# Two attention stages with a ring of eight, three score banks and row sums by a product with ones

### Which function is being tuned?

```python
x = x + _L0_conv_ref(_gn(x), ...)          # group norm, attention with relative positions
t = _to_tokens(x)                          # 256 x 192
t = t + _L1_attn_ref(_ln_t(t), ...)        # layer norm, causal attention
t = t + _L1_ffn_ref(_ln_t(t), ...)         # layer norm, router, 8 experts, top 2

# inside either attention
qkv = x @ qkv_w + qkv_b
attn = softmax(q * scale @ k.T + bias_or_mask)
out = (attn @ v) @ proj_w + proj_b

# inside the experts
h = silu(x @ gate.T) * (x @ up.T) @ down.T
out = out + w[:, None] * h
```

### What does the change do?

`PT` becomes a ring of eight heads, and the second scores go through three banks (4, 5, 6) and not two. The maxima are taken by pairs of heads, and TensorE's order of the batches is written out. The row sums come from a second product of the exponentials with a tile of ones (`units`), 32 rows for each head, so they lie on the same partitions as the values; VectorE takes the reciprocal and multiplies for the first two batches, and for the last ScalarE forms the inverse as exp(-ln). The product is then projected without being turned, with a projection weight laid out by batches that holds the bias in the row of the ones. The transposes, their copies and the division after them are gone. Casts of ScalarE stand at other places, two of them in the expert stage, and GpSimd's subtractions wait until each layer norm is done.

```diff
+RING = 2 * BATCH
+ST_BANKS = (4, 5, 6)
...
-        wproj = [wlin[:, :, l * 4 * DIM + 3 * DIM:(l + 1) * 4 * DIM] for l in range(2)]
+        wproj = [place(P, NB, DIM) for l in range(2)]
...
-        PT = place(P, BATCH, 2 * TOKENS)
+        PT = place(P, RING, 2 * TOKENS)
...
+        units = sb("units", [P, VW])
...
@@ GpSimd @@
                 for m in range(PARTS):
                     lower(p, m)
+            pool.wait_ge(sem("L1_xn"), TC)
             lower(4, 0)
+            lower(4, 1)

             pool.wait_ge(sem("L1_QS"), 2)
-            for m in range(1, PARTS):
-                lower(4, m)
-            for p in (5, 6):
-                for m in range(PARTS):
-                    lower(p, m)
+            lower(4, 2)
+            for m in range(PARTS):
+                lower(5, m)
+            lower(6, 0)
+            lower(6, 1)
+            pool.wait_ge(sem("acc_set"), 1)
+            lower(6, 2)
...
@@ ScalarE @@
+                if l == 1:
+                    upper(4, 2)
...
-                    if h >= BATCH:
-                        act.wait_ge(sem(L + "PV"), b)
-                    a.activation(PT[:, h % BATCH, 0:n], PS[:, 4 + h % 2, 0:n], ACT.Exp).then_inc(sem(L + "PT"), 1)
-                    if h % BATCH == BATCH - 1:
-                        for p, m in ((((2, 0), (2, 1)), ((2, 2), (3, 0)), ((3, 1), (3, 2))),
-                                     (((5, 2),), ((6, 0),), ((6, 1),)))[l][b]:
-                            upper(p, m)
-                act.wait_ge(sem(L + "OT_ps"), 1)
-                a.copy(OT[0:HALF, :, :], PS[0:HALF, 2, :].rearrange("p (c n) -> p c n", c=2)).then_inc(sem(L + "OT"), 1)
-                if l == 1:
-                    act.wait_ge(sem("L1_PV"), NB)
-                places = (((4, 0), (4, 1), (4, 2)), ((6, 2), (7, 0), (7, 1), (7, 2)))[l]
-                for p, m in places[0:2]:
-                    upper(p, m)
+                    if h >= RING:
+                        act.wait_ge(sem(L + "PV"), b - 1)
+                    a.activation(PT[:, h % RING, 0:n], PS[:, ST_BANKS[h % 3], 0:n], ACT.Exp).then_inc(sem(L + "PT"), 1)
+                    for p, m in ({7: ((2, 0), (2, 1)), 9: ((2, 2), (3, 0)), 11: ((3, 1),)}, {3: ((5, 2),), 7: ((6, 0),), 9: ((6, 1),)})[l].get(h, ()):
+                        upper(p, m)
+
+                act.wait_ge(sem(L + "last_sums"), 1)
+                a.activation(inverse_last, PS[:, 6, 0:TOKENS], ACT.Ln).then_inc(sem("sums_log"), 1)
+                act.wait_ge(sem("sums_log"), l + 1)
+                a.activation(inverse_last, inverse_last, ACT.Exp, scale=-1.0).then_inc(sem(L + "inverse_last"), 1)
+                places = (((3, 2), (4, 0), (4, 1)), ((6, 2),))[l]
+                upper(*places[0])
                 act.wait_ge(sem(f"variance{l + 1}"), TC)
                 root(lrt[:, 1, :], lrs[:], lmv[:, :, 1])
-                for p, m in places[2:]:
+                for p, m in places[1:]:
                     upper(p, m)
...
+            act.wait_ge(sem("L1_PV"), NB)
+            upper(7, 0)
             act.wait_ge(sem("logit_shift"), 1)
...
-                    if n == 0 and 5 <= u < 11 and u % 2:
-                        upper(8, (u - 5) // 2)
+                    if n == 0 and 1 <= u < 11 and u % 2:
+                        upper(7 + (u + 1) // 6, (u + 1) // 2 % 3)
...
@@ VectorE @@
-                    for t in range(TC):
-                        keys = TOKENS if l == 0 or t == 1 else P
-                        v.tensor_reduce(negm[:, t, cols], PS[:, 0:BATCH, t * TOKENS:t * TOKENS + keys],
-                                        AX.X, ALU.max, negate=True).then_inc(sem(L + "negm"), 1)
+                    for pair in range(2):
+                        dve.wait_ge(sem(L + "S"), 2 * b + pair + 1)
+                        cols = slice(b * BATCH + 2 * pair, b * BATCH + 2 * pair + 2)
+                        banks = slice(2 * pair, 2 * pair + 2)
+                        if l == 0:
+                            ins = v.tensor_reduce(negm[:, :, cols].rearrange("p t h -> p h t"),
+                                                  PS[:, banks, :].rearrange("p h (t n) -> p h t n", t=TC),
+                                                  AX.X, ALU.max, negate=True)
+                        else:
+                            for t in range(TC):
+                                ins = v.tensor_reduce(negm[:, t, cols], PS[:, banks, t * TOKENS:t * TOKENS + (t + 1) * P],
+                                                      AX.X, ALU.max, negate=True)
+                        ins.then_inc(sem(L + "negm"), 1)
...
-                def drained(b):
+                for b in range(NB):
+                    maxima(b)
+                    turned(b)
+                for b in range(NB - 1):
                     dve.wait_ge(sem(L + "PV"), b + 1)
-                    src = PS[:, 6, b * TOKENS:(b + 1) * TOKENS] if b < 2 else PS[:, 7, 0:TOKENS]
-                    v.tensor_copy(OS[:, b, :], src).then_inc(sem(L + "OS"), 1)
...
+                    link(v.reciprocal(inverse, PS[:, b, TOKENS:2 * TOKENS]))
+                    v.tensor_tensor(OS[:, b, :], PS[:, b, 0:TOKENS], inverse, ALU.mult).then_inc(sem(L + "OS"), 1)
+                dve.wait_ge(sem(L + "PV"), NB)
+                dve.wait_ge(sem(L + "inverse_last"), 1)
+                v.tensor_tensor(OS[:, NB - 1, :], PS[:, NB - 1, 0:TOKENS], inverse_last, ALU.mult).then_inc(sem(L + "OS"), 1)
...
@@ TensorE @@
-                    b, bank = h // BATCH, 4 + h % 2
+                    b, bank = h // BATCH, ST_BANKS[h % 3]
...
+                def values_and_sums(b):
+
+                    pe.wait_ge(sem(L + "PT"), BATCH * (b + 1))
+                    if b == 0:
+                        pe.wait_ge(sem(L + "negm"), 2 * 2 + 1)
+                        if l == 0:
+                            pe.wait_ge(sem("units_set"), 1)
+                    weighted(b, b, 0, value)
+                    if b == 0:
+                        maxima_rows(2)
+                    weighted(b, b, TOKENS, unit).then_inc(sem(L + "PV"), 1)
+
+                def projected(b):
+
+                    pe.wait_ge(sem(L + "OS"), b + 1)
+                    if b == 0:
+                        pe.wait_ge(sem(f"wproj{l}_in"), 16)
+                    for t in range(TC):
+                        ins = mm(PS[:, 3, t * DIM:(t + 1) * DIM], OS[:, b, t * P:(t + 1) * P], wproj[l][:, b, :],
+                                 start=(b + t == 0), stop=(b == NB - 1), skip_group_check=True)
+                    return ins
+
+                scores(0, 0)
+                scores(0, 1)
                 pe.wait_ge(sem(L + "KT"), NB)
-                keep_warm(4, (10, 8)[l])
+                keep_warm(4, (2, 1)[l])
+                scores(1, 0)
+                keep_warm(4, (6, 4)[l])
                 maxima_rows(0)
-                for b in range(NB):
-                    if b + 1 < NB:
-                        scores(b + 1)
-                    for i in range(BATCH):
-                        scores_T(b * BATCH + i)
-                    if b + 1 < NB:
-                        maxima_rows(b + 1)
-                    values(b)
-                keep_warm(4, 3)
-
-                pe.wait_ge(sem(L + "OS"), NB)
-                for t in range(TC):
-                    for b in range(NB):
-                        ins = tr(PS[:, t, b * P:(b + 1) * P], OS[:, b, t * P:(t + 1) * P], ident)
-                ins.then_inc(sem(L + "O_ps"), 1)
-                keep_warm(4, 5)
-                transpose_tokens(OA, 2, sem(L + "OA"), sem(L + "OT_ps"))
-                keep_warm(4, 4)
...
+                scores(1, 1)
+                for h in range(4):
+                    scores_T(h)
+                    if h == 2:
+                        scores(2, 0)
+                maxima_rows(1)
+                scores(2, 1)
+                for h in range(4, 8):
+                    scores_T(h)
+                values_and_sums(0)
+                scores_T(8)
+                scores_T(9)
+                values_and_sums(1)
+                scores_T(10)
+                scores_T(11)
+                projected(0)
+                pe.wait_ge(sem(L + "PT"), HEADS)
+                weighted(NB - 1, 6, 0, unit).then_inc(sem(L + "last_sums"), 1)
+                weighted(NB - 1, NB - 1, 0, value).then_inc(sem(L + "PV"), 1)
+                projected(1)
+                projected(NB - 1).then_inc(sem(L + "proj_ps"), 1)
                 keep_warm(7, 13)
```

More of the change, by code:

```diff
@@ L59 @@
 GATE_BANKS, UP_BANKS = (0, 1), (2, 3, 7)
-EARLY = 2 * 2 * 3 * DIM + 2 * 2 * DIM + GH * 2 * REL + 2 * TOKENS + TC * HEADS * VW + BATCH * 2 * TOKENS + NB * TOKENS + 12
+RING = 2 * BATCH
+ST_BANKS = (4, 5, 6)
+EARLY = 2 * 2 * 3 * DIM + 2 * NB * DIM + GH * 2 * REL + 2 * TOKENS + TC * HEADS * VW + RING * 2 * TOKENS + NB * TOKENS + 12
 LASTCUT = -(-NCH[-1] // 2) * CW[-1]
@@ L133, in place @@
             return got.rearrange(f"p ({' '.join(names)}) -> p {' '.join(names)}", **dict(zip(names[1:], shape[1:])))
-        wlin = place(HALF + 1, 2, 2 * 4 * DIM)
```

(91 more changed lines are left out.)

### What does the profiler show before the change?

The page is one execution under the profiler, slowest core; times in us unless marked ns, Lnnn a source line. Parts: engine busy times, 40 slices in busy tenths (PEclk is TensorE's granted clock), DMA queues, the critical chain, the costliest instruction groups (busy, mean ns, idle before and its releaser), DMA issues.

```text
span 160.8 us, 4089 instructions
## 1 busy us (share of the span) xinstructions
PE 143.1 (89%) x1642; PEld 107.2 (67%) x1642; DVE 83.7 (52%) x228; ACT 91.4 (57%) x204; POOL 81.5 (51%) x83
## 2 busy tenths in 40 slices
PE   7899879877799899988897999999998999999940
PEld 3447665543456478666563548899998999999820
DVE  2540968652133245644128598557645755537450
ACT  3023899546726359558565386667665665566510
POOL 4930007937484009862754215899994654345300
PEclk9999999997899999999999999999999999999996
DMA  5999600299837900766301930000000000000001
GB/s 144 271 271 355 276 8 0 63 316 436 298 154 246 426 19 0 244 264 188 138 4 23 415 161 0 4 4 0 4 4 4 4 0 4 0 4 0 4 2 55
DMA packets 5959, 19.36 MB, mean 120 GB/s; under 512 B 465, under 2 KB 1841, under 8 KB 5426
## 3 DMA queue, kind: packets, MB, share of 16 engines
q1 hardware_dynamic: 5938, 19.08, 34.0%
HBM read 18.88 MB, written 0.20 MB: 119 GB/s over the span
## 4 chain that ended last, share of the span: by engine, by line
PE 69%; DVE 13%; ACT 6%; DMA 3%; issue 3%; POOL 3%; DVEq 0%; POOLq 0%; ACTq 0%
PE PS L1029 14%; PE PS L783 10%; PE PS L1075 8%; PE PS L1036 7%; ACT early L406 4%; PE PS L926 3%; PE PS L776 3%; PE PS L777 3%; DMA staged<-in_gateup 3%; PE PS L852 3%; PE PS L911 2%; DVE shared L576 2%; PE PS L997 2%; PE PS L770 2%; POOL wgu_sb L293 2%
## 5 line engine op out<-in xcount | busy, mean ns | idle before, releaser
L293 POOL TENSOR_TENSOR wgu_sb<-staged,wgu_sb 128x432 f16<-128x432 f32 (+6 forms) x21 | 35.3, 1700 | 24.7 <-ACT wgu_sb L339 15.9
L783 PE MATMUL PS<-neg 128*128 128x512 f16 x125 | 31.4, 391 | 1.2 <-POOL neg L269 1.0
L301 POOL TENSOR_TENSOR wdh<-wd_sb,wdh 120x384 f16<-120x384 f32 (+11 forms) x26 | 21.7, 846 | 17.2 <-ACT wdh L439 11.7
L692 DVE TENSOR_TENSOR sel<-PS,sel 122x256 f16<-122x256 f32 (+13 forms) x33 | 13.2, 399 | 20.9 <-ACT sel L450 20.9
L783 PEld LDWEIGHTS PS<-neg 128*128 128x128 f16 x125 | 12.0, 100 | 13.3 <-issue 1.7
L1029 PE MATMUL PS<-early,wgu_sb 128*120 128x128 f16 (+6 forms) x282 | 20.5, 222 | 0.0
L1075 PE MATMUL PS<-wdh,sel 122*128 122x192 f16 (+7 forms) x180 | 18.8, 245 | 0.8 <-DVE sel L692 0.7
L339 ACT CAST wgu_sb<-staged 128x432 f16<-128x432 f32 (+6 forms) x21 | 17.4, 874 | 3.3 <-DMA staged<-in_gateup 3.3
L439 ACT CAST wdh<-wd_sb 120x384 f16<-120x384 f32 (+11 forms) x26 | 12.4, 481 | 11.4 <-PE PS L1075 11.4
L1029 PEld LDWEIGHTS PS<-early,wgu_sb 128*120 128x120 f16 (+6 forms) x282 | 17.9, 128 | 1.2
L406 ACT ACTIVATE early<-PS 128x512 f32<-128x512 f32 (+1 forms) x24 | 12.3, 543 | 7.1 <-PE PS L914 7.1
(11 more groups left out here) (166 smaller groups left out, 256.2 us busy)
## 6 DMA issues: line engine op xcount, KB each, us to landing
staged<-in_gateup SPq DMA_DIRECT2D x1, 1980.0 KB, 7.6
wd_sb<-in_down SPq DMA_DIRECT2D x1, 1920.0 KB, 13.8
staged<-in_gateup SPq DMA_DIRECT2D x1, 1633.5 KB, 6.6
wd_sb<-in_down SPq DMA_DIRECT2D x1, 1536.0 KB, 10.2
staged<-in_gateup SPq DMA_DIRECT2D x1, 1344.0 KB, 6.6
staged<-in_gateup SPq DMA_DIRECT2D x1, 1281.0 KB, 5.8
shared<-in_down SPq DMA_DIRECT2D x1, 1248.0 KB, 7.9
staged<-in_gateup SPq DMA_DIRECT2D x1, 1134.0 KB, 7.1
```

Source lines behind the costliest of these rows:

```text
L293: g.tensor_tensor(wgateup[e][1][:, m, c0:c1], staged_piece(p)[:, m, :], wgateup[e][0][:, m, c0:c1], ALU.subtract).then_inc(sem("lower"), 1)
L301: g.tensor_tensor(wd_half[1][0:w, u % NDOWN, 0:nc_, :], wdown[e][:, j:j + nc_, :], wd_half[0][0:w, u % NDOWN, 0:nc_, :], ALU.subtract).the ...
L692: v.tensor_tensor(lower, PS[0:CW[e], UP_BANKS[u % 3], 0:nc_ * P], upper, ALU.subtract).then_inc(sem("hid_lower"), 1)
L783: mm(PS[:, bank, :], neg1[:], neg1[:].unsqueeze(1).broadcast_to([P, 4, P]), start=True, stop=True)
```

### What were the times without the change?

| what | before |
|---|---|
| time, median of 3 runs | 161.55 us (161.26 to 162.07) |
| the profiled execution, its own time | 162.63 us |
| span of its profile | 160.8 us |
| TensorE matmul busy | 143.1 us (89%) |
| VectorE busy | 83.7 us (52%) |
| ScalarE busy | 91.4 us (57%) |
| GpSimd busy | 81.5 us (51%) |
| chain that ended last, by engine | PE 69%, DVE 13%, ACT 6%, DMA 3%, issue 3%, POOL 3% |

### Faster or slower?

Faster: a run takes 4.5% less time than it did.

The changed kernel took 154.81 us (median of 4 runs, 153.78 to 156.11) against 161.42 us before. The ratio is 0.9552, 95% interval 0.9504 to 0.9601, which is 7.2 us of 161.42 us. The ratio leaves out the slowest execution, 156.11 us, as a slow one (over 1.5% above the fastest), while the median has all four and falls by 6.6 us.

The account below looks back on a forecast made before the run. TensorE was taken to wait in turn for ScalarE and VectorE in both attentions; -3.5 - 4.0 - 1.0 - 8.0 + 2.5 + 5.8 - 0.6 + 0.8 = -8.0 us, from 161.55 to 153.6 us, range 151.0 to 157.0 us.

Parts of the forecast that it names:

- new end of the stage: Both attentions' ends: transposes go, -8.0 us; inverse ahead of the last projection, +2.5 us; sums repeating the values' products, +5.8 us.
- moved casts, ring, banks and order: Attentions: casts moved to the eighth exponential, -3.5 us; three score banks and ring of eight, 4.0 of 6.4 us.
- row maxima by pairs: Both attention stages: row maxima taken by pairs start earlier, -0.5 us per stage, an estimate.
- a later transfer's wait: Ahead of the second attention: no term in the prediction, which spoke only of the transfer stopping ScalarE in the first.
- GpSimd's wait for the second norm: Second layer norm: VectorE's first small operation took 0.80 us while GpSimd worked, 0.17 us in the first norm; -0.6 us.
- two casts in the expert stage: Expert stage: two casts move in, where ScalarE has gaps but TensorE is on the chain; +0.8 us.
- Moving the casts takes off 3.5 us: First attention: casts moved to the eighth exponential, so exponentials no longer wait behind a 2.29 us transfer stop and 1.33 us casts.
- the ring takes off 4.0 us: Attentions: with three score banks and a ring of eight TensorE needn't stand on each batch's exponentials; 4.0 of 6.4 us.
- By then the transfer will have landed: First attention: by the eighth exponential the weight transfer that stopped ScalarE for 2.29 us will have landed; part of -3.5 us.
- the early scaling on VectorE: Attentions: VectorE's early scaling, a reciprocal of 256 columns, should finish while TensorE computes the next batch; no size given.

### Why was the prediction right, and where its steps were not?

The forecast was 153.6 us, 8.0 us below 161.55 us, with a range of 151 to 157 us. The changed kernel took 154.81 us, ratio 0.9552 (0.9504 to 0.9601). Direction and size held. The sum came out nearly right because errors in its terms cancelled, which is luck. Term by term, in us:

| term of the forecast | forecast | in the traces |
|---|---|---|
| new end of the stage (no transposes, inverse, extra products) | +0.3 | -4.1 |
| moved casts, ring, banks and order | -7.5 | -4.6 |
| row maxima by pairs (first maximum after the first scores) | -1.0 | -0.9 |
| a later transfer's wait, put at nothing | 0 | +1.8 |
| GpSimd's wait for the second norm | -0.6 | +0.4 |
| two casts in the expert stage | +0.8 | 0 |
| sum | -8.0 | -7.4 |

**The main cause** is that the two attentions became shorter, from 24.54 to 18.97 us and from 20.70 to 17.57 us from their first row maximum to the residual sum, 8.7 us together (forecast: 7.2 us, the maxima left aside). It has two parts of nearly equal size. With the new end of the stage alone (row sums by a product with ones, nothing turned back; ring, order and the first attention's casts as before; the maxima by pairs, the other casts and GpSimd's waits as changed) the attentions took 21.12 and 19.99 us, 4.1 us less, and the kernel 158.60 us. Ring of eight, third bank, order and moved casts together took off the other 4.6 us. What the first part owes to the things kept with the new end was not taken apart by a run.

**The new end was mis-sized.** The forecast counted -8.0 us for the transposes that go, +2.5 us for the inverse and +5.8 us for the extra products with ones, +0.3 us in all; with the new end alone the attentions fell by 4.1 us. From the end of the last exponential to the residual sum that run took 3.56 and 3.34 us, before 6.52 and 6.31 us. That is -5.9 us, where the transposes, the inverse and the last batch's sums had come to -3.6 us. Ahead of that, the sums of the first two batches had been put at +3.9 us: from the first maximum to the end of the last exponential the second attention did become 2.3 us longer (14.39 to 16.65 us), but the first 0.5 us shorter (18.02 to 17.56 us). Two reasons show.

- The inverse costs no time in the chain. In the first attention after the change, TensorE computes the last values and starts the projection while ScalarE and VectorE make the inverse (timeline of the changed kernel: start and length in us; line 930 has sums and values, line 959 the projection):

```profile
41.95 1.05 PE L930 MATMUL PS<-early 128*32 128x256 f32 x16
42.20 0.38 ACT L420 ACTIVATE sq<-PS 128x256 f32<-128x256 f32 x1 [0.48 <-PE PS L930]
42.61 0.42 ACT L422 ACTIVATE sq<-sq 128x256 f32<-128x256 f32 x1
42.92 1.61 PE L959 MATMUL PS<-early 128*128 128x192 f32 x8
...
43.13 0.42 DVE L641 TENSOR_TENSOR early<-PS,sq 128x256 f32<-128x256 f32 x1 [1.52 <-ACT sq L422]
...
44.57 0.56 DVE L645 TENSOR_TENSOR xs<-xs,PS 128x384 f32<-128x384 f32 x1 [1.01 <-PE PS L959]
```

The products with line 959 begin with an earlier batch's share, so 43.13 + 0.42 us is in time for the last one. From the end of the last exponential to the residual sum it is 41.00 to 44.57 us, 3.57 us, and 3.40 us in the second attention.

- In the first attention the kernel before lost TensorE's clock, which the forecast didn't see. Its windows (stretch, length, TensorE's busy time, granted clock, DMA share, GB/s):

```profile
35.30:36.60 1.30, 0.13 (x2) 1.00 1.04 410
36.60:38.30 1.70, 1.14 (x10) 1.00 1.11 448
38.30:41.70 3.40, 3.39 (x24) 0.51 0.87 358
41.70:45.00 3.30, 2.46 (x27) 0.99 0.90 336
```

Behind ScalarE's stop on a weight transfer (2.29 us) and its casts TensorE was busy for 1.27 of 3.0 us (the first two windows), and then had half its clock for 3.4 us: sixteen passes of the values took 1.93 us and not 1.07 us, eight products of second scores 0.21 us and not 0.11 us in the chain, 1.7 us in all. With the new end alone the transfer stopped ScalarE for 2.53 us as well, but TensorE was busy for 2.08 us of the same 3.0 us and the granted clock stayed at 1.00:

```profile
35.30:38.30 3.00, 2.08 (x18) 1.00 1.07 424
```

That the added sums are what kept it busy is argued and not shown. Nor need every execution have lost as much: this one took 162.63 us at a mean granted clock of 0.980, and seven others, run beside the first experiments, took from 160.98 us at 0.992 to 163.09 us at 0.978. The page "TensorE: Matmul & The Clock Gate" of the Trainium skill says in Part 1 that the clock is throttled by default and that activity releases it; the two levels in this trace, 0.51 and 1.00, agree.

**"Moving the casts takes off 3.5 us" and "the ring takes off 4.0 us" were counted as separate gains, and they are not.** Against the first attention with the new end alone, 21.12 us, moving the casts alone gave 21.81 us, ring, banks and order alone 22.94 us, and both 18.97 us. Each hides the other. Take the transfer's stop away, and the fifth exponential still waits 3.45 us for TensorE, which first does the first batch's values and sums, because the ring holds four, and the third batch's scores, because the order says so; and the moved casts, now between the last four exponentials, stop TensorE for 1.03 us. Take that order away, and ScalarE still stands 2.06 us on the transfer and casts 1.33 us, and TensorE runs at about half its clock for 3 us, which costs some 1.4 us, an estimate from the 0.53 granted. In whole runs: 158.60 us with neither, 159.07 us (ratio to before 0.9823, 0.9752 to 0.9895) with the casts moved, 158.55 us (0.9795, 0.9716 to 0.9874) with ring, banks and order, 154.81 us with both. In the second attention, where no cast stood on a transfer, ring, banks and order gave 2.4 us by themselves (19.99 to 17.57 us). Of all this the third bank gives 0.8 us per attention: with two, they took 19.79 and 18.33 us.

**"By then the transfer will have landed" held for the transfer it was said of, and failed two transfers later.** That step stopped at the piece whose wait it saw. The fifth piece's buffer comes free at the same time as before (40.23 us, before 40.34 us), and its transfer took 8.47 us (6.6 us before); the second attention now comes 5.9 us earlier and its first copy stands behind that transfer in ScalarE's program, and ScalarE waited 2.20 us. A transfer of 6.0 us, as in the trace with two banks for the second scores, would have landed at 46.2 us (an estimate), before ScalarE was free at 46.5 us. From the normalised rows to the second attention's first maximum it takes 11.50 us; in runs without the wait 9.72 us, so 1.8 us of the gain is given back. The trace of the kernel with GpSimd's wait taken out has it too (2.13 us). With the copy put ahead of the casts the stretch was 1.5 us shorter, but the whole took 154.58 us (0.9534, 0.946 to 0.9608), which can't be told apart; how much of the wait each execution has stays open, as transfers of this size (1344 KB) took 5.9 to 8.6 us from trace to trace.

**"GpSimd's wait saves 0.6 us in the second norm" was half the story.** The norm became 0.29 us shorter; VectorE's first small operation fell from 0.80 to 0.17 us, but the inverse root that comes back from ScalarE had hidden part of that. The held-back subtraction then met the router (the changed kernel, GpSimd and VectorE):

```profile
80.28 2.69 POOL L296 TENSOR_TENSOR wgu_sb<-staged,wgu_sb 128x1320 f16<-128x1320 f32 x1 [5.87 <-DVE sq L760]
```
```profile
82.29 0.84 DVE L655 TENSOR_TENSOR early<-rg 128x128 f32<-128x128 f32 x1
83.05 0.76 DVE L656 TENSOR_TENSOR early<-rg 128x128 f32<-128x128 f32 x1
```

The same two operations took 0.29 and 0.52 us before. The first ends at 83.13 us, 0.16 us after GpSimd's subtraction; the second runs beside GpSimd's next one, which the held-back subtraction pushed to 0.86 us behind the logits (0.37 us ahead of them with the wait taken out). The router took 3.41 us and not 2.71 us; with GpSimd's wait taken out it took 2.70 us and the norm 3.05 us. So the wait costs 0.3 us on balance where 0.6 us of gain was forecast. The Trainium skill, page "SBUF — State Buffer", section "Who interferes with whom", says that a VectorE instruction with two inputs in SBUF contends with a GpSimd instruction that reads SBUF, because its second input comes through a read interface that the two share. These rows agree: 0.84 us beside GpSimd and 0.29 us alone.

**"+0.8 us in the expert stage" was charged for nothing.** From the first list to the last sum's start it is 63.67 us before and 63.65 us after. The two casts fit into ScalarE's gaps.

**What held:** the early scaling on VectorE is hidden. Its reciprocal of 256 columns takes 1.76 us, and TensorE computes the next batch meanwhile, as forecast. Row maxima by pairs were sized about right.

### What carries over to other kernels?

Two waits that run side by side hide each other: taking one or the other away gained nothing (the first attention became 0.7 and 1.8 us longer, as other costs came on top), taking both away made it 2.15 us shorter. Before a wait is priced at its length, see what the engine would wait for next. An engine that works through its program in order, as ScalarE does here, carries every wait to what stands behind it, so when a stage is made faster, follow each transfer whose start doesn't move, and each helper's work that is held back, to the next place that it meets. A stop that leaves TensorE idle is to be priced with the clock that it may lose afterwards: 1.7 us in one stage here, and nothing behind a stop of 1.03 us.

### What did the runs show of the hardware?

- The granted clock fell to 0.51 for 3.4 us in the kernel before (TensorE busy 1.27 of the 3.0 us ahead) and to 0.53 for 3 us in the changed kernel with only the first attention's casts at their old places (0.09 of 2.60 us). It stayed at 1.00 in the run with the new end and the moved casts, where TensorE did nothing from 43.00 to 44.03 us.
- VectorE's reciprocal is slow for its size: 1.76 us for 256 columns out of PSUM, against 0.42 us for the multiplication of as many. ScalarE's logarithm and exponential of the same 256 columns took 0.38 and 0.42 us.
- Thirty-two passes with float32 operands and 32 output rows each (values and sums of four heads, two passes for each product) took 1.93 us in the first attention at full clock, 0.97 us for each sixteen.
